# One attention and mixture-of-experts block: another order of the engines' work between the last attention heads and the first feed-forward batch

## The chip, the core and the metric

The kernel runs on one core of a Trainium2 chip. The core has five engines that run their own instruction streams and meet only through semaphores: TensorE (PE, matrix products), VectorE (DVE), ScalarE (ACT), GpSimd (POOL) and SyncE (SP), which here issues every transfer. The metric is the time of one execution in device microseconds; of several runs the median counts.

## What is computed

For each of 8 batch entries of 512 tokens and 256 channels, all in float32:

```python
h = layernorm(x) * (1 + ca) + sa
x = x + ga * attention(h)          # 16 heads of 128, causal softmax, z W_O summed over heads
h = layernorm(x) * (1 + cb) + sb
gate = h Wg + bg                   # 8 logits; weights of the 6 best by softmax, experts 0..5 used
x = x + gb * (sum_n w_n (silu(h Wgate_n + bgate_n) * (h Wup_n + bup_n)) Wdown_n + ...
              + silu(h Ws_up + bs_up) Ws_down + bs_down)
```

The six vectors sa, ca, ga, sb, cb, gb per entry come from a small product at the start.

## The kernel before

**Products.** Each float32 product is made of three passes: both operands are split into a rounded part (`_hi`, written by ScalarE) and a remainder (`_lo`, written by VectorE or GpSimd), and hi*hi, lo*hi, hi*lo are added in PSUM. So behind each product stand an evacuation and a remainder, and TensorE waits on a semaphore for the remainder (`z_split`, `pt_split`, `v_split`, `f_ht_split`).

**Stages.** The first layer runs over all 8 entries, 16 heads each: 128 steps, called heads here. Step h of an entry issues on TensorE the scores of head h, the queries and keys of head h+1, the projection of head h-3 (`project`), the weighted values of head h-2 (`weighted_values`) and, in odd heads, a pair's values. The softmax runs on VectorE (row maximum, reciprocal), ScalarE (exponential) and GpSimd (normalizing). VectorE turns the normalized rows in 32x32 blocks, SyncE stores them to DRAM (`p_dram`) and loads them back turned (`pt_lo`, four transfers); ScalarE rounds these (`round_turned`) and GpSimd writes the remainder (`split_turned`). Each SyncE instruction stands in one queue: first the store, then a wait for it, then the four loads.

The second layer runs over the 8 entries as "batches". In each, TensorE makes two shared products (`shared_up`), six `expert_up` (a gate and an up product each, 12 matmuls), `shared_down` and six `down_product`. Its input, the second hidden input, is x normalized ("centred", `second_apply`), transposed to two chunks (`second_transposes`), evacuated with shift and scale (`second_evacuate`), rounded (`second_round`) and split (`second_split_lo`). Routing follows: `logits` and `logit_transposes` on TensorE, `logits_read`, `logits_turned_read`, `ranks` and `weights` on VectorE, `weight_transposes` on TensorE. The six weights of each token are stored to DRAM (`weights_to_dram`, 12 KB) and loaded to all 128 partitions by two transfers of 768 KB (`weights_spread`, the broadcast); GpSimd multiplies with them (`weigh`), VectorE ends the gated product (`glu`).

**The seam.** The two layers overlap. In the last entry's heads (`last=True`) the second layer's first input, the weights' splits (`up_round`, `down_round`, `up_lo`, `down_lo`) and the first routing are done at the heads that the constants at the top name. Behind the last head each engine runs a `tail()`, an order written out by hand, in which the last heads' remaining steps (heads 13, 14 and 15 of the last entry, `HEADS - 3` to `HEADS - 1`) are mixed with the first batch's products and with the second batch's input. Heads 12 to 15 below are those of the last entry. An engine does its list strictly in order: whatever stands behind a waiting instruction waits too.

PSUM has 8 banks. The second input's two chunks both went through bank 2 (`EARLY`), one after the other, since bank 1 also holds the up half of expert 1.

Of the kernel before, what the change touches and what calls it, by code (L numbers as in the profile page):

```python
# [39 lines left out]
V_BANK = (1, 2)  # L40
# [33 lines left out]
def both_layers(nc, shared, x, wqk_d, wv_d, wo_d, c_d, wmod_d, up_d, down_d, small, small_loads, x1, p_dram, out):  # L74
# [32 lines left out]
    ROUTE = 9  # L107
    LAG = 3
    G_BANK, U_BANK, F_BANK, MISC = (3, 4), (0, 1), (2, 5), (6, 7)
    EARLY = F_BANK[0]  # L110

    W_HI, W_LO, W_HI2, W_RAW = 0, NG, 4 * NG, 5 * NG
    W_COLS = 6 * NG
# [4 lines left out]
    UP_AT = {7: 0, 8: 1, 9: 2, 10: 3, 11: 4, 12: 5, 14: 6}  # L118
    DOWN_LOAD_AT = 11
    DOWN_ORDER = (3, 0, 1, 2)  # L120
    DOWN_HI_AT = {13: (0,), 14: (1,), 15: (2, 3)}
    DOWN_LO_AT = {14: (0,), 15: (1,)}
    ZERO_AT, GATE_WEIGHTS_AT = 9, 10
    LOGITS_AT, WEIGHTS_AT = 12, 14
    SECOND_MEASURE = {12: (0, 1, 2), 13: (3,)}
    PAIR_DONE = 2 * PAIRS * (B - 1)

    w_dram = nc.dram_tensor("w_dram", [B, NE, SEQ], F32).ap()
# [1 line left out]
    with ExitStack() as ctx:  # L130
# [221 lines left out]
        def _(sp):  # L352
# [11 lines left out]

            def step(i, h, b, n, before, first=False, last=False):
                two = h % 2
                if last and h == H - 1:
                    sp.wait_ge(w_staged, HEADS)
                    weights_spread(0)
                sp.wait_ge(blocks_turned, i * len(T_PIECES) + len(T_PIECES))  # L370
                if not first or h >= 2:
                    sp.wait_ge(pt_loaded[two], (b * (H // 2) + h // 2) * QUADS * DMA_INC)
                sp.dma_start(p_dram[two].rearrange("c p n -> p c n"),
                             blocks[:].rearrange("p c s q -> p c (s q)")).then_inc(blocks_stored, DMA_INC)
                sp.wait_ge(blocks_stored, i * DMA_INC + DMA_INC)
                if not first or h >= 2:
                    sp.wait_ge(z_psum, before)
                for c in range(QUADS):
                    sp.dma_start(pt_lo[two][c * Q:(c + 1) * Q].bitcast(F32).rearrange("p r s q -> p r (s q)"),  # L379
                                 p_dram[two, c].rearrange("(r i) n -> i r n", i=Q)).then_inc(pt_loaded[two], DMA_INC)  # L380
                if h == XIN_AT:
                    sp.wait_ge(ln_psum, b * DC + DC)
                    if last:
                        sp.wait_ge(y_free, 2 * DMA_INC)
                    sp.dma_start(xin[:], rows(x1, 0) if last else rows(x, b + 1)).then_inc(x_loaded, DMA_INC)
                if h == STORE_AT:
                    if first:
                        sp.wait_ge(g8_ready, 1)
                    else:
                        sp.wait_ge(x1_ready, b)  # L390
                        sp.dma_start(rows(x1, b - 1), y[:]).then_inc(y_free, DMA_INC)
                    sp.dma_start(xres[:], rows(x, b)).then_inc(xres_loaded, DMA_INC)
                if first:
                    for k in range(CHUNKS):
                        if h == WV_AT[k] + 1:
                            sp.wait_ge(wv_split[k], 1)
                            sp.dma_start(stage[:, k * CHUNK:(k + 1) * CHUNK], wo_d[:, k * CHUNK:(k + 1) * CHUNK])\
                              .then_inc(wo_loaded[k], DMA_INC)
                    if h == H - 1:
                        for k in range(CHUNKS):  # L400
                            sp.wait_ge(wo_split[k], 1)
                        sp.dma_start(stage[:, 0:up_d.shape[1]], up_d).then_inc(up_loaded, DMA_INC)
                if last and h == SECOND_XIN_AT:
                    sp.wait_ge(ln_psum, B * DC + DC)
                    sp.wait_ge(y_free, 3 * DMA_INC)
                    sp.dma_start(xin[:], rows(x1, 1)).then_inc(f_x_loaded, DMA_INC)
                if last and h == DOWN_LOAD_AT:
                    sp.wait_ge(up_split, 4)
                    sp.dma_start(stage[:, 0:(NE + NS) * D], down_d).then_inc(down_loaded, DMA_INC)
                if last and h == WEIGHTS_AT:  # L410
                    weights_to_dram(0)
                if last and h == SMALL_AT:
                    for dst, src in small_loads:
                        sp.dma_start(dst, src).then_inc(small_loaded, DMA_INC)
# [42 lines left out]
        def _(pool):  # L457
# [37 lines left out]
            def step(i, h, b, n, before, first=False, last=False):  # L495
# [17 lines left out]
                    route_constants()  # L513
                if last and h in UP_AT:
                    up_lo(UP_AT[h])
                if last and h == H - 3:
                    second_norm_rstd(1)
                if last:
                    for k in DOWN_LO_AT.get(h, ()):
# [44 lines left out]
                pool.tensor_tensor(y[:], y[:], xres[:], ALU.add).then_inc(y_ready, 1)  # L564

            def tail():
                down_lo(2)
                weigh(0, 0)
                down_lo(3)
                split_turned(HEADS - 1, 1)  # L570
                weigh(0, 1)
                second_split_lo(1)
                weigh(0, 2)
                weigh(0, 3)
                weigh(0, 4)
                second_norm_rstd(2)
# [14 lines left out]
        def _(act):  # L591
# [48 lines left out]
            def step(i, h, b, n, before, first=False, last=False):  # L640
# [14 lines left out]
                    route_rows(0, V_BANK[0])  # L655
                if h == SPLIT_AT - 1:
                    ht_round(b + 1, 1 - n)
                if h >= 1:
                    round_turned(i - 1, b, h - 1)
                elif not first:  # L660
                    round_turned(i - 1, b - 1, H - 1)
                if last and h == H - 1:
                    act.wait_ge(s_psum, 3 * HEADS)
                    for m in range(NS):
                        shared_half(0, m)
                if not first or h >= 2:
                    z_evacuate(i - 2)
                if h % 2:
# [93 lines left out]

            def tail():
                silu(0, 0)
                act.wait_ge(f_ln_psum, 1)
                act.wait_ge(ht_split, B * DC + DC)
                second_evacuate(1, (EARLY, EARLY))
                silu(0, 1)
                act.wait_ge(o_done, O_BEFORE + 13)
                hi(0, 0)  # L770
                second_round(1)
                z_evacuate(HEADS - 2)
                round_turned(HEADS - 1, B - 1, H - 1)
                hi(0, 1)
                silu(0, 2)
                act.wait_ge(v_psum, 2 * PAIRS * B)
                hi(0, 2)
                silu(0, 3)
                z_evacuate(HEADS - 1)
                silu(0, 4)  # L780
                route_exp(1)
                hi(0, 3)
# [33 lines left out]
        def _(dve):  # L816
# [94 lines left out]
            def step(i, h, b, n, before, first=False, last=False):  # L911
# [16 lines left out]
                    ht_rest(b + 1, 1 - n, REST_CHUNK[h])  # L928
                if last and h == GATE_WEIGHTS_AT:
                    gate_weights_split()  # L930
                if last and h in SECOND_MEASURE:
                    second_statistics(1, SECOND_MEASURE[h])
                if last and h == WEIGHTS_AT:
                    dve.wait_ge(f_consts, 5)
                    weights(0)
                if last and h == H - 1:
                    second_apply(1, (0, 1))
                dve.wait_ge(p_exp, i * NT + NT)
                dve.reciprocal(inv_sum[:], row_sum[:]).then_inc(sum_inv, 1)  # L939
                more = not last or h < H - 1  # L940
# [7 lines left out]
                        qk_lo(i + 1, 1)  # L948
                if last and h == LOGITS_AT:
                    logits_read(0, V_BANK[0])  # L950
                    dve.wait_ge(f_consts, 5)
                    logits_turned_read(0, V_BANK[1])
                    ranks(0)
                if not first or h >= 2:
                    z_lo(i - 2)
                if h == GATE_AT and not first:
                    gate_output(b - 1, b * H)
                if h % 2:
# [118 lines left out]
                done.then_inc(f_read, 1)  # L1077

            def tail():
                second_apply(1, (2, 3))  # L1080
                for m in range(NS):
                    shared_lo(0, m)
                glu(0, 0)
                dve.wait_ge(o_done, O_BEFORE + 10)
                biases_split()
                lo(0, 0)
                z_lo(HEADS - 2)
                glu(0, 1)
                lo(0, 1)
                glu(0, 2)  # L1090
                lo(0, 2)
                logits_read(1, EARLY)
                glu(0, 3)
                z_lo(HEADS - 1)
                logits_turned_read(1, EARLY)
                ranks(1)
                glu(0, 4)
                gate_output(B - 1, HEADS)
                dve.wait_ge(acc_gated, B + 1)
# [51 lines left out]
        def _(pe):  # L1151
# [120 lines left out]
            def step(i, h, b, n, before, first=False, last=False):  # L1272
# [21 lines left out]
                if not first or h >= 3:  # L1294
# [2 lines left out]
                    if h == 3:  # L1297
                        pe.wait_ge(acc_gated, b + 1)
                    project(i - 3, (h - 3) % H)
                if last and h == LOGITS_AT:  # L1300
                    logit_transposes(0, V_BANK[1])
                if not first or h >= 2:
                    if h % 2 == 0:
                        pe.wait_ge(v_split, i)
                    weighted_values(i - 2, h % 2)
                if h % 2:
                    if first and h // 2 % (PAIRS // CHUNKS) == 0:
                        pe.wait_ge(wv_split[h // 2 // (PAIRS // CHUNKS)], 1)
# [73 lines left out]

            def tail():
                expert_up(0, 0)
                pe.wait_ge(v_split, HEADS)
                pe.wait_ge(f_ln_ready, 1)
                second_transposes(1, 0, EARLY)
                expert_up(0, 1)
                pe.wait_ge(f_ht32_ready, 1)
                second_transposes(1, 1, EARLY)  # L1390
                project(HEADS - 3, H - 3)
                weighted_values(HEADS - 2, 0)
                expert_up(0, 2)
                pe.wait_ge(f_ht_split, 1)
                logits(1, EARLY)
                expert_up(0, 3)
                project(HEADS - 2, H - 2)
                weighted_values(HEADS - 1, 1)
                logit_transposes(1, EARLY)
                expert_up(0, 4)  # L1400
                project(HEADS - 1, H - 1)
                pe.wait_ge(logit_read, 2)
# [137 lines left out]
```

## Time and profile before

| | us |
|---|---|
| three runs | 1554.93, 1556.0, 1557.15 (median 1556.0) |
| profiled execution, its own time | 1553.21 |
| its span, first to last instruction | 1551.2 |
| TensorE busy | 1516.6 (98%) |
| TensorE weight loads | 1366.5 (88%) |
| GpSimd, VectorE, ScalarE busy | 1040.3, 1034.1, 903.1 |

The profile is of one execution and has an instruction's start, length, what it read and wrote, and what ended the idle time ahead of it. The 2.0 us between the span and the execution's own time lie outside the recorded instructions. TensorE's matmuls are pipelined: one starts before the other's recorded end, so the pace is read from starts. The granted clock is the share of TensorE's full clock: 1.00 is 2.4 GHz, 0.50 is 1.2 GHz.

### The profile page before, as it was taken

How to read it: one execution, taken by the hardware profiler on the slowest of the kernel's cores; microseconds unless marked ns; L12 is line 12 of the kernel's file. 1: busy time of each engine (PE TensorE's matmuls, PEld its weight loads, DVE VectorE, ACT ScalarE, POOL GpSimd, SP SyncE). 2: the span in 40 equal slices, each digit the busy share in tenths (PEclk: the TensorE clock that was granted, in tenths of full speed). 3: DMA queues.
4: the chain of work that ended last, by engine and by line, in shares of the span. 5: the costliest groups of instructions: out<-in, count | busy, mean ns of one | idle time of the engine just before them, and what ended most of it. 6: DMA issues, size and time to landing. Idle time of an engine off the chain costs nothing.

```text
span 1551.2 us, 27518 instructions
## 1 busy us (share of the span) xinstructions
PE 1516.6 (98%) x9432; PEld 1366.5 (88%) x9432; DVE 1034.1 (67%) x2860; ACT 903.1 (58%) x1914; POOL 1040.3 (67%) x1014
## 2 busy tenths in 40 slices
PE   7899999999999999999999999999999979999998
PEld 5789989999999999998999999989998868888887
DVE  5676676667676766676767666766676856666643
ACT  4666656665655665566566666566557654544442
POOL 3897777777777877777777777867787762434332
PEclk9999999999999999999999999999999989999999
DMA  6554545445544454445444544544455442232231
GB/s 257 161 173 137 185 151 164 137 144 155 166 135 138 150 164 146 143 149 164 137 144 150 169 139 143 157 151 136 150 155 160 155 131 82 95 97 82 83 109 42
DMA packets 172429, 220.58 MB, mean 142 GB/s; under 512 B 12330, under 2 KB 168018, under 8 KB 171906
## 3 DMA queue, kind: packets, MB, share of 16 engines
q1 hardware_dynamic: 172290, 218.84, 44.8%
q8 instruction: 74, 1.21, 0.3%
q14 instruction: 65, 0.53, 0.1%
HBM read 126.42 MB, written 92.37 MB: 141 GB/s over the span
## 4 chain that ended last, share of the span: by engine, by line
PE 85%; DVE 4%; DMA 4%; ACT 3%; issue 1%; POOL 1%; SPq 1%; POOLq 0%; DVEq 0%; ACTq 0%
PE psum L1155 83%; DMA p_dram<-blocks 2%; DMA pt_lo<-p_dram 2%; ACT probs L644 1%; DVE blocks L893 1%; SPq L379 1%; PE psum L1164 1%; ACT pt_hi L619 1%; PE psum L1322 0%; DVE kt_lo L848 0%; PE psum L1316 0%; DMA stage<-in_wo 0%; DVE qt_lo L848 0%; DVE xin L833 0%; DVE z_lo L899 0%
## 5 line engine op out<-in xcount | busy, mean ns | idle before, releaser
L499 POOL TENSOR_SCALAR probs<-probs,inv_sum 128x512 f32<-128x512 f32 (+3 forms) x512 | 264.7, 537 | 265.3 <-DVE inv_sum L939 265.3
L486 POOL TENSOR_TENSOR pt_lo<-pt_lo,pt_hi 128x1280 fp32r<-128x1280 f32 x128 | 379.0, 2961 | 29.4 <-ACT pt_hi L619 28.6
L644 ACT ACTIVATE probs<-probs,neg_max 128x512 f32<-128x512 f32 (+3 forms) x512 | 281.8, 552 | 177.5 <-DVE neg_max L917 177.4
L619 ACT ACTIVATE pt_hi<-pt_lo 128x1280 fp32r<-128x1280 f32 x128 | 163.1, 1274 | 144.7 <-DMA pt_lo<-p_dram 144.5
L893 DVE STREAM_TRANSPOSE blocks<-probs 128x384 f32<-128x384 f32 (+2 forms) x640 | 236.6, 415 | 8.8 <-POOL probs L499 7.9
L917 DVE CUSTOM_DVE_ANT_0 probs<-psum,mask 128x512 f32<-128x512 f32 (+3 forms) x512 | 220.6, 485 | 6.4 <-PE psum L1155 5.7
L1155 PE MATMUL psum<-ht_hi,ws_hi 128*128 128x512 f32 x512 | 202.1, 395 | 0.0
L1155 PE MATMUL psum<-ht_lo,ws_hi 128*128 128x512 f32 x512 | 201.8, 394 | 0.0
L1155 PE MATMUL psum<-ht_hi,ws_lo 128*128 128x512 f32 x512 | 201.5, 394 | 0.0
L899 DVE TENSOR_TENSOR z_lo<-psum,z_hi 128x512 fp32r<-128x512 f32 x128 | 88.4, 691 | 154.3 <-ACT z_hi L625 154.0
L1155 PE MATMUL psum<-kt_hi,qt_hi 128*128 128x512 f32 (+3 forms) x512 | 170.6, 333 | 9.0 <-DVE v_lo L963 4.6
L480 POOL TENSOR_TENSOR ws_lo<-wqk,ws_hi 128x512 fp32r<-128x512 f32 x128 | 165.2, 1291 | 19.5 <-POOL ws_hi L478 4.4
L1155 PE MATMUL psum<-pt_lo,v_hi 128*128 128x512 f32 (+3 forms) x512 | 166.0, 324 | 0.0
L1155 PE MATMUL psum<-pt_hi,v_lo 128*128 128x512 f32 (+3 forms) x512 | 165.7, 324 | 0.0
L1155 PE MATMUL psum<-kt_lo,qt_hi 128*128 128x512 f32 (+3 forms) x512 | 165.5, 323 | 0.0
L1155 PE MATMUL psum<-pt_hi,v_hi 128*128 128x512 f32 (+3 forms) x512 | 165.5, 323 | 0.0
L1155 PE MATMUL psum<-kt_hi,qt_lo 128*128 128x512 f32 (+3 forms) x512 | 165.4, 323 | 0.0
L1155 PE MATMUL psum<-wo_hi,z_hi 128*128 128x256 f32 x512 | 144.0, 281 | 0.1
L1155 PE MATMUL psum<-wo_lo,z_hi 128*128 128x256 f32 x512 | 143.2, 280 | 0.0
L1155 PE MATMUL psum<-wo_hi,z_lo 128*128 128x256 f32 x512 | 142.9, 279 | 0.0
L1155 PE MATMUL psum<-wv_hi,ht_hi 128*128 128x256 f32 x512 | 141.8, 277 | 0.0
L1155 PE MATMUL psum<-wv_lo,ht_hi 128*128 128x256 f32 x512 | 141.3, 276 | 0.0
(189 smaller groups left out, 3860.9 us busy)
## 6 DMA issues: line engine op xcount, KB each, us to landing
p_dram<-blocks SPq DMA_DIRECT2D x128, 640.0 KB, 3.1
pt_lo<-p_dram SPq DMA_DIRECT2D x512, 160.0 KB, 3.0
wqk<-w_dram SPq DMA_DIRECT2D x8, 768.0 KB, 5.2
stage<-w_dram SPq DMA_DIRECT2D x8, 768.0 KB, 5.2
xin<-in_x SPq DMA_DIRECT2D x8, 512.0 KB, 4.6
xres<-in_x SPq DMA_DIRECT2D x8, 512.0 KB, 5.3
x_dram<-y SPq DMA_DIRECT2D x8, 512.0 KB, 4.3
xin<-x_dram SPq DMA_DIRECT2D x8, 512.0 KB, 4.3
```

The costliest lines, as they stand in the source:

```text
L379: sp.dma_start(pt_lo[two][c * Q:(c + 1) * Q].bitcast(F32).rearrange("p r s q -> p r (s q)"), p_dram[two, c].rearrange("(r i) n -> i r n", ...
L480: pool.tensor_tensor(ws[1][:], src, ws[0][:], ALU.subtract).then_inc(w_staged, 1)
L486: pool.tensor_tensor(flat[1], flat[1].bitcast(F32), flat[0], ALU.subtract).then_inc(pt_split, 1)
L499: pool.tensor_scalar(row, row, inv_sum[:, t:t + 1], 1.0, ALU.mult, ALU.mult).then_inc(p_norm, 1)
L619: act.activation(pt_hi[h % 2][:].rearrange("p r s q -> p (r s q)"), pt_lo[h % 2][:].bitcast(F32).rearrange("p r s q -> p (r s q)"), ACT.Copy)\
L644: act.activation(row, row, ACT.Exp, bias=neg_max[:, t:t + 1], scale=-1.0, accum_out=row_sum[:, t:t + 1]).then_inc(p_exp, 1)
L893: dve.transpose(blocks[:, :, first:first + 3 * (count - 1) + 1:3, :].rearrange("p c j q -> p j c q"), probs[:, at:at + count * P].rearrang ...
L899: dve.tensor_tensor(z[1][:], psum[:, Z_BANK, :], z[0][:], ALU.subtract).then_inc(z_split, 1)
L917: dve.tensor_tensor_reduce(out=probs[:, tile_at(t):tile_at(t + 1)], in0=psum[:, S_BANK[t], S_COL[t]:S_COL[t] + width], in1=mask[:, SEQ - w ...
L1155: last = pe.matmul(out, stationary(s), moving(m), start=start and n == 0, stop=stop and n == len(PASSES) - 1, skip_group_check=skip)
L1164: last = pe.transpose(psum[:, banks[c], t * P:(t + 1) * P], xin[:, t, c * P:(c + 1) * P], ident[:])
```

## The change

No arithmetic is added or taken away. The order changes on all five engines.

- SyncE: the 12 KB of weights are stored at the start of head 14, ahead of its store of blocks; the broadcast is issued in head 14 between the store of its blocks and their four loads, and not in head 15.
- VectorE: all statistics of the second input are taken in head 12 (three tiles there and one in head 13 before); tiles 0 and 1 are centred in head 13 and tiles 2 and 3 in head 15 (before: 0 and 1 in head 15, 2 and 3 at the tail's start). `z_lo` of head 10 goes between the two reads of the logits, ahead of `ranks`. The tail has another order.
- GpSimd: the second input's `second_norm_rstd` follows head 12, and not head 13; `weigh(0, 0)` is the tail's first call, and two `down_lo` go behind `weigh(0, 2)`.
- ScalarE: in head 15 the two shared halves come ahead of `round_turned` of head 14; two `down_round` move from head 15 to the tail; in the tail the second input is evacuated and rounded as one piece, with `round_turned` of head 15 between.
- TensorE: in head 12 the logit transposes follow the weighted values of head 10; in the tail the projection of head 13 comes right behind `expert_up(0, 0)`, then both chunks of transposes into banks 2 and 1, then the weighted values of head 14.

```diff
     G_BANK, U_BANK, F_BANK, MISC = (3, 4), (0, 1), (2, 5), (6, 7)
-    EARLY = F_BANK[0]
+    EARLY = (F_BANK[0], U_BANK[1])
 
...
     DOWN_ORDER = (3, 0, 1, 2)
-    DOWN_HI_AT = {13: (0,), 14: (1,), 15: (2, 3)}
+    DOWN_HI_AT = {13: (0,), 14: (1,)}
     DOWN_LO_AT = {14: (0,), 15: (1,)}
...
     LOGITS_AT, WEIGHTS_AT = 12, 14
-    SECOND_MEASURE = {12: (0, 1, 2), 13: (3,)}
+    SECOND_MEASURE_AT = 12
+    SECOND_CENTER = {13: (0, 1), 15: (2, 3)}
     PAIR_DONE = 2 * PAIRS * (B - 1)
...
                 two = h % 2
-                if last and h == H - 1:
-                    sp.wait_ge(w_staged, HEADS)
-                    weights_spread(0)
+                if last and h == WEIGHTS_AT:
+                    weights_to_dram(0)
                 sp.wait_ge(blocks_turned, i * len(T_PIECES) + len(T_PIECES))
...
                 sp.wait_ge(blocks_stored, i * DMA_INC + DMA_INC)
+                if last and h == WEIGHTS_AT:
+                    sp.wait_ge(w_staged, HEADS)
+                    weights_spread(0)
                 if not first or h >= 2:
...
                     sp.dma_start(stage[:, 0:(NE + NS) * D], down_d).then_inc(down_loaded, DMA_INC)
-                if last and h == WEIGHTS_AT:
-                    weights_to_dram(0)
                 if last and h == SMALL_AT:
...
                     up_lo(UP_AT[h])
-                if last and h == H - 3:
+                if last and h == SECOND_MEASURE_AT:
                     second_norm_rstd(1)
...
             def tail():
+                weigh(0, 0)
+                split_turned(HEADS - 1, 1)
+                second_split_lo(1)
+                weigh(0, 1)
+                weigh(0, 2)
                 down_lo(2)
-                weigh(0, 0)
                 down_lo(3)
-                split_turned(HEADS - 1, 1)
-                weigh(0, 1)
-                second_split_lo(1)
-                weigh(0, 2)
                 weigh(0, 3)
...
                     ht_round(b + 1, 1 - n)
+                if last and h == H - 1:
+                    act.wait_ge(s_psum, 3 * HEADS)
+                    for m in range(NS):
+                        shared_half(0, m)
                 if h >= 1:
...
                     round_turned(i - 1, b - 1, H - 1)
-                if last and h == H - 1:
-                    act.wait_ge(s_psum, 3 * HEADS)
-                    for m in range(NS):
-                        shared_half(0, m)
                 if not first or h >= 2:
...
                 silu(0, 0)
-                act.wait_ge(f_ln_psum, 1)
-                act.wait_ge(ht_split, B * DC + DC)
-                second_evacuate(1, (EARLY, EARLY))
-                silu(0, 1)
+                second_evacuate(1, EARLY)
+                round_turned(HEADS - 1, B - 1, H - 1)
+                second_round(1)
+                z_evacuate(HEADS - 2)
                 act.wait_ge(o_done, O_BEFORE + 13)
                 hi(0, 0)
-                second_round(1)
-                z_evacuate(HEADS - 2)
-                round_turned(HEADS - 1, B - 1, H - 1)
+                silu(0, 1)
+                down_round(2)
+                silu(0, 2)
                 hi(0, 1)
-                silu(0, 2)
+                down_round(3)
                 act.wait_ge(v_psum, 2 * PAIRS * B)
                 hi(0, 2)
+                z_evacuate(HEADS - 1)
                 silu(0, 3)
-                z_evacuate(HEADS - 1)
                 silu(0, 4)
...
                     gate_weights_split()
-                if last and h in SECOND_MEASURE:
-                    second_statistics(1, SECOND_MEASURE[h])
+                if last and h == SECOND_MEASURE_AT:
+                    second_statistics(1)
+                if last and h in SECOND_CENTER:
+                    second_apply(1, SECOND_CENTER[h])
                 if last and h == WEIGHTS_AT:
...
                     weights(0)
-                if last and h == H - 1:
-                    second_apply(1, (0, 1))
                 dve.wait_ge(p_exp, i * NT + NT)
...
                     logits_read(0, V_BANK[0])
+                if not first or h >= 2:
+                    z_lo(i - 2)
+                if last and h == LOGITS_AT:
                     dve.wait_ge(f_consts, 5)
...
                     ranks(0)
-                if not first or h >= 2:
-                    z_lo(i - 2)
                 if h == GATE_AT and not first:
...
             def tail():
-                second_apply(1, (2, 3))
                 for m in range(NS):
...
                 biases_split()
+                z_lo(HEADS - 2)
                 lo(0, 0)
-                z_lo(HEADS - 2)
                 glu(0, 1)
...
                 glu(0, 2)
+                logits_read(1, EARLY[0])
                 lo(0, 2)
-                logits_read(1, EARLY)
+                z_lo(HEADS - 1)
+                logits_turned_read(1, EARLY[0])
+                ranks(1)
                 glu(0, 3)
-                z_lo(HEADS - 1)
-                logits_turned_read(1, EARLY)
-                ranks(1)
                 glu(0, 4)
...
                     project(i - 3, (h - 3) % H)
-                if last and h == LOGITS_AT:
-                    logit_transposes(0, V_BANK[1])
                 if not first or h >= 2:
...
                     weighted_values(i - 2, h % 2)
+                if last and h == LOGITS_AT:
+                    logit_transposes(0, V_BANK[1])
                 if h % 2:
...
                 expert_up(0, 0)
+                project(HEADS - 3, H - 3)
                 pe.wait_ge(v_split, HEADS)
                 pe.wait_ge(f_ln_ready, 1)
-                second_transposes(1, 0, EARLY)
+                for c in range(DC):
+                    second_transposes(1, c, EARLY[c])
+                weighted_values(HEADS - 2, 0)
+                pe.wait_ge(f_ht32_ready, DC)
                 expert_up(0, 1)
-                pe.wait_ge(f_ht32_ready, 1)
-                second_transposes(1, 1, EARLY)
-                project(HEADS - 3, H - 3)
-                weighted_values(HEADS - 2, 0)
                 expert_up(0, 2)
+                project(HEADS - 2, H - 2)
                 pe.wait_ge(f_ht_split, 1)
-                logits(1, EARLY)
+                logits(1, EARLY[0])
+                weighted_values(HEADS - 1, 1)
                 expert_up(0, 3)
-                project(HEADS - 2, H - 2)
-                weighted_values(HEADS - 1, 1)
-                logit_transposes(1, EARLY)
+                logit_transposes(1, EARLY[0])
                 expert_up(0, 4)
```

## Rows read from the trace of the kernel before

**Rows 1.** TensorE's timeline, tail: start us, us, instruction, [idle before <- what ended it].

```profile
1257.63 0.40 PE L1155 MATMUL psum<-ht_hi,wv_lo 128*128 128x512 f32 x1
...
1261.67 1.09 PE L1316 MATMUL psum<-ident,xin 128*128 128x128 f32 x4 [3.65 <-DVE xin L981]
...
1270.23 0.40 PE L1155 MATMUL psum<-ht_hi,wv_hi 128*128 128x512 f32 x1
...
1272.77 0.39 PE L1155 MATMUL psum<-ht_hi,wv_lo 128*128 128x512 f32 x1
...
1278.80 0.80 PE L1322 MATMUL psum<-ht_hi,wo_hi 128*128 128x512 f32 x1 [5.65 <-POOL ht_lo L554]
```

**Rows 2.** Two stretches: length, engines' busy us (instructions), granted clock, DMA share, GB/s.

```profile
1261.60:1265.10 3.50, 3.43 (x10) 2.90 (x11) 3.43 (x6) 0.78 (x1) 1.06 (x1) 0.51 0.70 185
...
1278.80:1282.20 3.40, 3.40 (x8) 2.72 (x9) 1.41 (x3) 0.63 (x1) 1.63 (x1) 0.51 0.00 0
```

**Rows 3.** Timeline of VectorE in head 15 and the tail.

```profile
1247.42 1.73 DVE L981 TENSOR_SCALAR xin<-xin,f_mv,f_rstd 128x256 f32<-128x256 f32 x2
...
1257.31 0.69 DVE L899 TENSOR_TENSOR z_lo<-psum,z_hi 128x512 fp32r<-128x512 f32 x1 [4.46 <-ACT z_hi L625]
```

**Rows 4.** Timeline of GpSimd in head 12 and in the tail.

```profile
1221.70 2.92 POOL L486 TENSOR_TENSOR pt_lo<-pt_lo,pt_hi 128x1280 fp32r<-128x1280 f32 x1
...
1276.40 2.35 POOL L554 TENSOR_TENSOR ht_lo<-ht,ht_hi 128x1024 fp32r<-128x1024 f32 x1
```

**Rows 5.** SyncE queue's timeline, heads 14 and 15: start, issue time, transfer.

```profile
1243.86 0.38 SPq L373 DMA_DIRECT2D p_dram<-blocks  x1
...
1247.06 1.73 SPq L379 DMA_DIRECT2D pt_lo<-p_dram  x4
...
1251.56 0.82 SPq L426 DMA_DIRECT2D wqk<-w_dram  x2
...
1252.87 0.37 SPq L373 DMA_DIRECT2D p_dram<-blocks  x1
...
1260.53 1.75 SPq L379 DMA_DIRECT2D pt_lo<-p_dram  x4
```

**Rows 6.** Timeline of ScalarE in head 15.

```profile
1251.60 1.28 ACT L619 ACTIVATE pt_hi<-pt_lo 128x1280 fp32r<-128x1280 f32 x1 [2.80 <-DMA pt_lo<-p_dram]
...
1252.90 1.28 ACT L731 ACT_TABLE_LOAD   x1
...
1256.70 0.58 ACT L625 ACTIVATE z_hi<-psum 128x512 fp32r<-128x512 f32 x1
```

**Rows 7.** Chain that ended last, one piece: start, duration, what, count.

```profile
1267.10 3.31 PE psum L1155 x24
```

**Rows 8.** Timeline of TensorE in heads 12 and 14.

```profile
1221.52 0.42 PE L1329 MATMUL psum<-ident,wqk 16*128 16x16 f32 x4 [1.37 <-DVE wqk L1002]
...
1236.52 0.44 PE L1155 MATMUL psum<-kt_hi,qt_hi 128*128 128x384 f32 x1 [0.61 <-DVE v_lo L963]
```

**Rows 9.** Timeline of VectorE in heads 12 and 13.

```profile
1215.94 1.07 DVE L970 BATCH_NORM_STATS2 f_stats<-xin 128x6 f32<-128x256 f32 x3
...
1217.35 0.18 DVE L939 RECIPROCAL inv_sum<-row_sum 128x4 f32<-128x4 f32 x1 [0.34 <-ACT probs L644]
...
1222.30 2.37 DVE L1011 TENSOR_TENSOR f_logit<-f_logit 128x32 f32<-128x32 f32 x1
...
1230.38 0.42 DVE L970 BATCH_NORM_STATS2 f_stats<-xin 128x6 f32<-128x256 f32 x1
...
1231.25 0.17 DVE L976 TENSOR_SCALAR f_mv<-f_mv 128x4 f32<-128x4 f32 x1
```

**Rows 10.** Timeline of TensorE near the start: two short waits.

```profile
24.17 0.47 PE L1155 MATMUL psum<-kt_hi,qt_hi 128*128 128x512 f32 x1 [1.50 <-DVE kt_lo L848]
...
53.60 0.69 PE L1155 MATMUL psum<-kt_hi,qt_hi 128*128 128x384 f32 x1 [1.33 <-ACT gates L686]
```

**Rows 11.** Granted clock right behind the second of these waits.

```profile
54.00:56.00 2.00, 2.00 (x9) 2.00 (x9) 0.39 (x1) 0.73 (x3) 1.95 (x1) 0.50 0.55 159
```

## The prediction, made before the changed kernel ran

> **What bounds the kernel now.** I read the slices of the page first: TensorE is busy in nearly every slice, and only those around 1250 to 1300 us fall short, two of them with a lower granted clock. The list of what TensorE waited for has its two longest waits of the second half there, one on VectorE's centred second input (L1316) and one on GpSimd's split of the hidden input (L1322). So the stretch from head 15 to the first feed-forward products was read instruction by instruction, engine by engine.
>
> In it, expert_up(0, 0) ends its last matmul at 1257.63 + 0.23 = 1257.86 (0.23 is the pace of twelve such matmuls, 2.54 us over 11 starts, first and last in [rows 1]). The next thing, the transposes of the hidden input, starts at 1261.67: **3.8** us idle. Then the twelve matmuls of expert_up(0, 2) end at 1272.77 + 0.23 = 1273.00 and the logits start at 1278.80: **5.8** us idle [rows 1]. Behind each wait the granted clock stands at 0.51, that is mostly at 1.2 GHz, half of 2.4: the ten instructions behind the first take 3.43 us, the eight behind the second 3.40 us [rows 2], so half of each, **1.7** and **1.7**, is lost. Together 3.8 + 1.7 + 5.8 + 1.7 = **13.0** us. Everything behind is TensorE's own work, back to back, to the end, and what other engines do there starts from TensorE's products. So a shift of this stretch is a shift of the end, one for one.
>
> **The change, part by part.**
>
> *Centring.* The transposes waited because tiles 2 and 3 were centred in the tail, after the values' remainders. Now tiles 0 and 1 are centred in head 13 and tiles 2 and 3 in head 15, at the place where tiles 0 and 1 were (1247.42 + 1.73 = 1249.15 [rows 3]). That is 8 us ahead of their use, so the 3.8 us wait on this is gone, with its clock loss of 1.7.
>
> *One evacuation in the place of two rounds.* The two chunks of transposes go to two banks, one behind the other, and not with a product between them; ScalarE evacuates both, then rounds. GpSimd's split (2.35 us [rows 4]) thus starts after split_turned of head 15, not after that and two others. Before, ScalarE took up head 15's rounding last of all, and everything behind it on GpSimd was late. This takes the 5.8 + 1.7 away, provided head 15's blocks arrive in time (checked below).
>
> *The broadcast, which is the cost.* SyncE now issues the two broadcast loads (768 KB each) in head 14, ahead of the four loads of head 14's turned blocks, where they were behind them. Alone, a store of 640 KB landed 1247.06 - 1243.86 = 3.20 us after its issue; head 15's store, issued 1252.87 - 1251.56 = 1.31 us behind the broadcast, landed after 1260.53 - 1252.87 = 7.66 us, 4.46 later [rows 5]. The broadcast thus holds the queue for 1.31 + 4.46 = 5.8 us from its issue. Head 14's loads, alone, were used 1251.60 - 1247.06 = 4.54 us after their issue began [rows 5, 6]. Behind a broadcast issued at 1247.06 they land between 1247.06 + 5.8 + 3.2 = 1256.1 (they move as a store does, their issue hidden) and 1247.06 + 5.8 + 4.54 = 1257.4 (nothing hidden). I take the middle, L = **1256.7**, 5.1 us later than before.
>
> What is queued behind it: on ScalarE, round_turned(14), then z_evacuate(13), then two value evacuations. The two shared halves, moved ahead, take from 1252.90 to 1256.70 in the old trace, table load included [rows 6]; now they run while the load is under way, at no cost as long as L is later than some 1252.7. Then come 1.28 us of rounding, 0.61 from z_evacuate's start to z_lo's (1257.31 - 1256.70), and 0.69 of z_lo [rows 3, 6], and project(13), now the first thing behind expert_up(0, 0), may start: L + 2.58 = 1259.3. TensorE is there at 1257.86, so a new wait of **1.4** us appears (0.8 to 2.1 for the two bounds of L).
>
> *Does anything else in the new tail wait?* project and weighted_values take 3.3 us as a pair [rows 7], an expert_up 12 x 0.23 = 2.8. weighted_values(14) follows the project and eight transposes, at about 1261.5; it needs GpSimd's split, L + 1.28 + 2.92 [rows 4, 6] and little more: about 1261.1. Covered by 0.4. Head 15's store goes behind head 14's loads; its own loads start near 1258.5 and land near 1263.0 (4.54 as before). Rounding, split_turned (2.92) and second_split_lo (2.35) end at 1263.0 + 1.28 + 2.92 + 2.35 = 1269.6. TensorE by then has weighted_values(14), expert_up(0, 1), expert_up(0, 2) and project(14): 1261.5 + 3.3 + 5.6 = 1270.4. Covered by 0.8; if that cover goes, the rest is paid one for one at the logits. The moved down_round, down_lo, logits_read and z_lo calls end microseconds before shared_down and the later products need them, so I put them at nothing.
>
> *Heads 12 to 14.* TensorE waited 1.37 us for logits_read before the logit transposes; they now follow weighted_values(10), and that wait goes [rows 8]. But this doesn't reach the end: in head 14 TensorE waited 0.61 us for VectorE's value remainders [rows 8], so VectorE sets the pace there. Its chain: tile 3's statistics and the aggregation (1230.38 to 1231.25 + 0.17, 1.04 us) move to head 12, ahead of the reciprocal, which had 0.34 us of slack: 0.7 later [rows 9]. GpSimd runs off that reciprocal, so its split of head 11, which ends at 1221.70 + 2.92 = 1224.62 [rows 4], also ends 0.7 later. The first small addition of ranks took 2.37 us and ended at 1224.67 [rows 9], right with that split: it was held until GpSimd was done, and will be held 0.7 longer. In return z_lo(10), 0.69 as in [rows 3], no longer follows ranks. Net: a loss of about 0.0 to 0.1; I take **0.1**. Centring in head 13 stands where the 1.04 us of statistics stood, in the shadow of the exponentials; as 1.73 [rows 3] it costs up to 0.7. Bounds for this stretch: a loss of 0.7 + 0.7 = 1.4, a gain of 1.37 + 0.61 = 2.0.
>
> The Trainium skill, "SBUF — State Buffer", section "Who interferes with whom", says that a VectorE instruction with two SBUF inputs and a GpSimd instruction that reads SBUF lock each other out for a whole instruction. The 2.37 us against 0.18 for another small operation [rows 9] agrees. By the lock the stretch loses 0.1; without it, ranks would end up to 2.2 earlier and the stretch gain the 2.0.
>
> **The sum.** 13.0 - 1.4 - 0.1, and 0.1 for the restart behind the new wait: **11.4** us less. The profiled execution took 1553.21 us (span 1551.2); it becomes 1541.8. The median of the three runs is 1556.0, 2.8 above the profiled one, and becomes **1544.6**.
>
> **The rivals.**
>
> *The clock falls in the new wait.* Near the start a wait of 1.50 us was followed by a full-speed matmul (0.47 us for 512 columns), one of 1.33 us by a slow one (0.69 for 384, against 0.44 in [rows 8]) with the granted clock at 0.50 behind it [rows 10, 11]. So 1.4 can go either way; it costs 1.7: 1546.3. The Trainium skill, "TensorE: Matmul & The Clock Gate", section "What's actually happening", says the gate follows recent activity by a watch that runs freely, not started by the kernel; by that rule the outcome depends on the phase, and the sum would be 11.4 or 9.7.
>
> *The broadcast is not felt.* If the loads share the queue rather than follow, L is 1252.4 or so and no wait appears: 13.0 - 0.1 = 12.9, 1543.1. Against it: the 4.46 us of the store.
>
> *VectorE's chain gains.* If ranks isn't held, 11.4 + 2.0: 1542.5.
>
> *Late landing.* If head 14's loads land only with head 15's store, 2 us or more later (1258.9), the wait is 3.6 and the clock falls: 13.0 - 3.6 - 1.7 - 0.2 = 7.5, 1548.5.
>
> *Slower, or the same.* The same mechanism at its extreme: the wait on L eats all when (L + 2.58 - 1257.86) + 1.7 = 13.0 - 0.2, L = 1266.4; beyond that the change is slower by each further microsecond. The broadcast would have to hold the queue for 5.8 + 9.7 = 15.5 us. Its place on the queue speaks for it, the store's 7.66 us against it.
>
> **How the numbers follow.** Forecast 0.46, clock falls 0.22, broadcast not felt 0.10, VectorE gains 0.08, late landing 0.09, same or slower 0.05. Predicted 1544.6. The range runs from the VectorE case, less a microsecond for the spread of the runs shown (1554.9 to 1557.2), 1541.5, to the late landing plus the same, 1549.5. 0.2% is 3.1 us, about what a measurement of this kernel can tell from no change. Every case but the last is beyond it: faster 0.95, within 0.02, slower 0.03.
>
> **What would show it.** Right: TensorE no longer waits on centring or on the hidden split; its one wait in the tail, before project(13), is 0.8 to 2.1 us and ends with z_lo; ScalarE takes head 14's rounding up near 1256.7 after waiting for the load; the second routing's weight transposes start about 11.4 us earlier; and head 15's scores start when they did. Wrong: a wait at the logits or on weighted_values(14) longer than 0.5 us, a lower clock behind project(13), or heads 12 to 14 moved by more than a microsecond.

## The result, and the profile after

Seven runs of the changed kernel gave a median of 1550.6 us (1548.1 to 1552.5) against 1555.0 for seven of the kernel before; the ratio of the runs, 0.9967 [0.9957, 0.9976], is 5.1 us less [3.7, 6.7], and the difference of the two medians is 4.4. The forecast was 11.4 less. The change is faster, by less than half of what was forecast, and the time lies above the range.

The two profiled executions differ by less (span 1551.2 and 1550.3), because the one of after was already 5.9 us late when it came to head 12 of the last entry, in code that the change doesn't touch. So all readings below are of the *seam*: from the first exponential of head 12 to the second routing's weight transposes (the first start of that line, L1336 to L1341 by kernel).

| kernel | head 12 starts at | heads 12 to 15 | head 15 to weight transposes | seam | ratio to before |
|---|---|---|---|---|---|
| before | 1215.02 | 31.49 | 54.68 | 86.17 | |
| changed | 1220.91 | 31.42 | 47.81 | 79.23 | 0.9967 [0.9957, 0.9976] |
| e1, changed again | 1216.93 | 32.94 | 47.54 | 80.48 | 0.9957 [0.9944, 0.9971] |
| e2, z_lo first | 1216.98 | 31.42 | 43.45 | 74.87 | 0.9938 [0.9925, 0.9950] |
| e3, biases in head 15 | 1215.82 | 31.37 | 43.32 | 74.69 | 0.9925 [0.9912, 0.9937] |
| e4, e3 with the broadcast back | 1219.30 | 31.38 | 48.84 | 80.22 | 0.9957 [0.9944, 0.9969] |
| e5, e3, evacuations first | 1213.31 | 31.44 | 43.22 | 74.66 | 0.9923 [0.9908, 0.9938] |
| e6, e3, head 12 undone | 1218.32 | 32.03 | 43.17 | 75.20 | 0.9934 [0.9920, 0.9948] |
| e7, before, centring alone | 1213.28 | 32.37 | 51.16 | 83.53 | 0.9982 [0.9971, 0.9993] |
| e8, e4, rounding late | 1216.13 | 31.42 | 49.35 | 80.77 | 0.9956 [0.9942, 0.9970] |

The seam of the changed kernel is 6.9 us shorter. The part behind the seam is as long as before: 1301.19 to 1551.2 and 1300.14 to 1550.3, 250.0 and 250.2.

SyncE's queue after, to set beside [rows 5]: the broadcast now stands between head 14's store and its loads.

```profile
1252.80 0.82 SPq L427 DMA_DIRECT2D wqk<-w_dram  x2
1253.67 2.28 SPq L382 DMA_DIRECT2D pt_lo<-p_dram  x4
1258.69 0.38 SPq L373 DMA_DIRECT2D p_dram<-blocks  x1
1263.98 1.73 SPq L382 DMA_DIRECT2D pt_lo<-p_dram  x4
```

ScalarE after, to set beside [rows 6]: head 14's rounding, z_evacuate(13), and later head 15's rounding and z_evacuate(14).

```profile
1262.35 1.27 ACT L620 ACTIVATE pt_hi<-pt_lo 128x1280 fp32r<-128x1280 f32 x1 [3.82 <-DMA pt_lo<-p_dram]
1263.53 0.58 ACT L626 ACTIVATE z_hi<-psum 128x512 fp32r<-128x512 f32 x1
...
1268.60 1.27 ACT L620 ACTIVATE pt_hi<-pt_lo 128x1280 fp32r<-128x1280 f32 x1
...
1270.73 0.58 ACT L626 ACTIVATE z_hi<-psum 128x512 fp32r<-128x512 f32 x1
```

Head 14's rounding starts 1262.35 - 1252.80 = 9.55 us after the broadcast's issue. The forecast had 9.64 (1256.7 - 1247.06). TensorE after, to set beside [rows 1]:

```profile
1263.45 0.40 PE L1156 MATMUL psum<-ht_hi,wv_lo 128*128 128x512 f32 x1
1264.89 0.38 PE L1156 MATMUL psum<-wo_hi,z_hi 128*128 128x256 f32 x1 [1.03 <-DVE z_lo L900]
...
1274.49 0.39 PE L1156 MATMUL psum<-ht_hi,wv_lo 128*128 128x512 f32 x1
1277.78 0.38 PE L1156 MATMUL psum<-wo_hi,z_hi 128*128 128x256 f32 x1 [2.91 <-DVE z_lo L900]
...
1281.52 0.40 PE L1323 MATMUL psum<-ht_lo,wo_hi 128*128 128x512 f32 x1
```

TensorE's table of two stretches after, behind its two waits, to set beside [rows 2] (the last three columns: granted clock, DMA share, GB/s):

```profile
1264.00:1268.00 4.00, 3.11 (x24) 2.98 (x25) 3.86 (x5) 2.62 (x6) 4.00 (x2) 1.00 0.61 164
1278.00:1281.50 3.50, 3.50 (x15) 3.24 (x15) 2.70 (x4) 1.16 (x3) 2.73 (x3) 0.52 0.00 0
```

The waits on xin (L1316) and on the hidden split (L1322) of [rows 1] are gone. The wait before project(13) is 1264.89 - 1263.68 = 1.2 us (1.4 forecast), with the clock at 1.00 behind it. But there is a second wait that the forecast had not: project(14), the projection of head 14, starts at 1277.78, 3.06 us behind the pace (1274.49 + 0.23), on z_lo(14), VectorE's remainder of head 14's weighted values, with the clock at 0.52 behind. From there to 1281.52, twelve projections and three logits take 3.74 us; at the full pace (0.118 and 0.23) 2.11: another 1.6. VectorE's timeline of the changed kernel says why:

```profile
1270.24 0.75 DVE L1062 SCALAR_TENSOR_TENSOR wqk<-psum,b_up,wqk 128x512 f32<-128x512 f32 x1 [1.28 <-POOL wqk L560]
1270.91 2.30 DVE L996 CAST wo_lo<-b_raw 40x256 fp32r<-40x256 f32 x1
1273.24 2.37 DVE L998 CAST wo_lo<-wo_lo 32x256 fp32r<-32x256 f32 x1
1275.64 1.37 DVE L999 TENSOR_TENSOR wo_lo<-b_raw,wo_lo 8x256 fp32r<-8x256 f32 x1
1277.04 0.69 DVE L900 TENSOR_TENSOR z_lo<-psum,z_hi 128x512 fp32r<-128x512 f32 x1
```

And GpSimd's, beside it:

```profile
1270.08 2.98 POOL L487 TENSOR_TENSOR pt_lo<-pt_lo,pt_hi 128x1280 fp32r<-128x1280 f32 x1
1273.01 2.46 POOL L555 TENSOR_TENSOR ht_lo<-ht,ht_hi 128x1024 fp32r<-128x1024 f32 x1
1275.43 2.71 POOL L560 TENSOR_TENSOR wqk<-wqk 128x512 f32<-128x512 f32 x2
```

ScalarE had z_hi ready at 1270.73 + 0.58 = 1271.3. z_lo(14) started at 1277.04, because the three small instructions of biases_split (L996 to L999, which split the experts' biases) stand ahead of it and took 2.30, 2.37 and 1.37 us, 6.0 in all. The first ends at 1273.21, right behind GpSimd's split (1273.06); the second at 1275.61, behind the hidden input's (1275.47). In the kernel before, the same three took 0.27, 0.28 and 0.41 us:

```profile
1264.40 0.27 DVE L994 CAST wo_lo<-b_raw 40x256 fp32r<-40x256 f32 x1
1264.71 0.28 DVE L996 CAST wo_lo<-wo_lo 32x256 fp32r<-32x256 f32 x1
1265.02 0.41 DVE L997 TENSOR_TENSOR wo_lo<-b_raw,wo_lo 8x256 fp32r<-8x256 f32 x1
```

GpSimd was idle beside them, from 1262.66 to 1272.34:

```profile
1261.34 1.32 POOL L537 TENSOR_TENSOR wo_lo<-stage,wo_hi 128x512 fp32r<-128x512 f32 x1
1272.34 2.89 POOL L486 TENSOR_TENSOR pt_lo<-pt_lo,pt_hi 128x1280 fp32r<-128x1280 f32 x1 [9.67 <-ACT pt_hi L619]
```

### The profile page after: what moved, and what is told of

Its sections match the earlier page's. It is cut to its first block, busy times and chain, and to the rows that moved or that the text cites. A ratio compares the mean times of both kernels' runs of the same rounds, so it can differ in the third digit from the quotient of the medians.

```text
span 1550.3 us, 27516 instructions
## 1 busy us (share of the span) xinstructions
PE 1517.4 (98%) x9432; PEld 1367.2 (88%) x9432; DVE 1035.1 (67%) x2860; ACT 901.6 (58%) x1914; POOL 1038.9 (67%) x1014
## 3 DMA queue, kind: packets, MB, share of 16 engines
q8 instruction: 74, 1.21, 0.3%
## 4 chain that ended last, share of the span: by engine, by line
PE 86%; DMA 4%; DVE 4%; ACT 3%; issue 1%; SPq 1%; POOL 0%; POOLq 0%; DVEq 0%
PE psum L1156 83%; DMA p_dram<-blocks 2%; DMA pt_lo<-p_dram 2%; ACT probs L645 1%; DVE blocks L894 1%; SPq L382 1%; ACT pt_hi L620 1%; PE psum L1165 1%; PE psum L1323 1%; DVE kt_lo L849 0%; DMA stage<-in_wo 0%; DVE qt_lo L849 0%; PE psum L1317 0%; DVE z_lo L900 0%; ACT qt_hi L615 0%
```

## The experiments

**e1: the changed kernel again.** No edit.

> The changed kernel as it is, once more. The seam (from head 12's first exponential of the last entry to the second routing's weight transposes) was 86.17 us before and 79.38 after, 6.8 less, but the profiled execution of after came to that seam 5.9 us later. Theory A: how late the kernel comes to the seam differs from execution to execution and has nothing to do with the change; then the seam is again 79.4 +- 0.5 while the exponential's start lies anywhere from 1215 to 1221. Theory B: the change itself makes the start 5.9 us later in every execution; then it starts at 1221 again. The median is 1549 to 1552 in both.

Head 12 starts at 1216.93, and over all ten executions anywhere from 1213.3 to 1220.9, for either order of the seam: theory A. The seam itself, 80.48, is longer than 79.4 +- 0.5 (the changed kernel's 79.38 in the expectation is 79.23 by the table). From head 15 on it is the same (47.54 against 47.81); heads 12 to 15 took 1.5 us more than expected. There TensorE has two short waits in head 14, of 0.8 and 1.2 us, in both executions of this kernel; the granted clock fell behind them in one and not in the other. The changed kernel's row of the table by stretches:

```profile
1242.30:1246.00 3.70, 3.70 (x20) 3.29 (x21) 3.45 (x17) 2.52 (x9) 2.57 (x1) 1.00 0.59 200
```

The same stretch of e1, counted from the start of its head 12:

```profile
1238.30:1242.00 3.70, 3.69 (x13) 3.33 (x14) 3.11 (x14) 2.29 (x8) 2.56 (x1) 0.57 0.58 199
```

The same pair of waits stands in the profiles of e2, e3, e4, e5 and e8, with the clock at 1.00 behind it: it fell in one of seven.

**e2: z_lo(14) ahead of the biases.**

```diff
 glu(0, 0)
+z_lo(HEADS - 2)
 dve.wait_ge(o_done, O_BEFORE + 10)
 biases_split()
-z_lo(HEADS - 2)
 lo(0, 0)
```

> The changed kernel with z_lo(14) ahead of biases_split on VectorE. Theory A: the biases' three small instructions (6.0 us here, 1.0 before) were held by GpSimd's work, and z_lo(14) behind them made TensorE wait 2.9 us and lose 1.65 to the clock; then project(14) waits no longer, seam 74.8, some 4.6 us less than the changed kernel, median about 1546.0; the biases still take 4 to 6 us but nobody waits. Theory B: VectorE is late anyway, since glu(0, 0) waits for weigh(0, 0), and another wait (hidden split or glu(0, 1)) takes over: gain under 1.5, median 1549 or more.

VectorE in e2:

```profile
1267.39 0.69 DVE L900 TENSOR_TENSOR z_lo<-psum,z_hi 128x512 fp32r<-128x512 f32 x1 [0.30 <-ACT z_hi L626]
1268.00 1.29 DVE L996 CAST wo_lo<-b_raw 40x256 fp32r<-40x256 f32 x1
1269.32 2.39 DVE L998 CAST wo_lo<-wo_lo 32x256 fp32r<-32x256 f32 x1
1271.74 1.41 DVE L999 TENSOR_TENSOR wo_lo<-b_raw,wo_lo 8x256 fp32r<-8x256 f32 x1
```

From the list of TensorE's waits in e2 (total us, times, longest), the only one on z_lo, before project(13):

```profile
PE psum L1156 <- DVE z_lo L900: 1.1, 1, 1.1
```

The biases still take 1.29 + 2.39 + 1.41 = 5.1 us, the first two again ending right behind GpSimd's instructions (1269.14 and 1271.57), but nobody waits for them: project(14) has no wait, the seam is 74.87, 4.4 shorter than the changed kernel's. Theory A.

**e3: the biases in head 15.**

```diff
 # VectorE, step, behind the turning of the blocks
+if last and h == H - 1:
+    dve.wait_ge(o_done, O_BEFORE + 10)
+    biases_split()
 # VectorE, tail
-dve.wait_ge(o_done, O_BEFORE + 10)
-biases_split()
 z_lo(HEADS - 2)
```

> The changed kernel with biases_split moved into head 15, behind the turning of the blocks, where VectorE and GpSimd are both idle for some 5 us. Theory A (held by GpSimd's work): the three instructions take about 1.0 us there, as before the change, and the seam is 74.8 or a few tenths less, median about 1546.0. Theory B (these instructions are slow by themselves behind the new order, whoever runs): they take 4 to 6 us there too.

GpSimd in e3, which has nothing to do from 1251.03 + 2.05 = 1253.08 to 1258.81:

```profile
1251.03 2.05 POOL L500 TENSOR_SCALAR probs<-probs,inv_sum 128x512 f32<-128x512 f32 x4
1258.81 2.94 POOL L487 TENSOR_TENSOR pt_lo<-pt_lo,pt_hi 128x1280 fp32r<-128x1280 f32 x1 [5.73 <-ACT pt_hi L620]
```

VectorE in e3, in that gap:

```profile
1253.50 0.24 DVE L999 CAST wo_lo<-b_raw 40x256 fp32r<-40x256 f32 x1
1253.77 0.28 DVE L1001 CAST wo_lo<-wo_lo 32x256 fp32r<-32x256 f32 x1
1254.09 0.41 DVE L1002 TENSOR_TENSOR wo_lo<-b_raw,wo_lo 8x256 fp32r<-8x256 f32 x1
...
1266.38 0.69 DVE L900 TENSOR_TENSOR z_lo<-psum,z_hi 128x512 fp32r<-128x512 f32 x1 [0.34 <-ACT z_hi L626]
```

The same three instructions take 0.24 + 0.28 + 0.41 = 0.9 us. Theory A, and with it the seam is 74.69. Its ratio, 0.9925 [0.9912, 0.9937], is below the changed kernel's in both of its measurements: 1543.2 us, 11.7 less than before by the ratio.

**e4: e3 with the broadcast back in head 15** (and the 12 KB store ahead of it at its old place).

```diff
-if last and h == WEIGHTS_AT:
-    weights_to_dram(0)
+if last and h == H - 1:
+    sp.wait_ge(w_staged, HEADS)
+    weights_spread(0)
 sp.wait_ge(blocks_turned, ...)
 ...
 sp.wait_ge(blocks_stored, ...)
-if last and h == WEIGHTS_AT:
-    sp.wait_ge(w_staged, HEADS)
-    weights_spread(0)
 ...   # four loads
+if last and h == WEIGHTS_AT:
+    weights_to_dram(0)
```

> As the kernel with the biases in head 15, and the broadcast back at its old place in head 15. Theory A (the broadcast holds head 14's loads back by 5 us): head 14's rounding starts about 4.5 us after its loads' issue instead of 8.7, the wait before project(13) (1.2 us) is gone; but head 15's store and loads now land behind the broadcast, their rounding about 2 us later, and a wait of about 1 us at the logits takes its place: within 0.7 us of the kernel with the biases in head 15. Theory B (the broadcast's place costs the 1.2 us and nothing comes back): 1.2 us less than that kernel.

Neither theory: 5.5 us more than e3. SyncE's queue in e4:

```profile
1255.87 0.82 SPq L427 DMA_DIRECT2D wqk<-w_dram  x2
1257.06 0.37 SPq L374 DMA_DIRECT2D p_dram<-blocks  x1
1266.43 1.74 SPq L380 DMA_DIRECT2D pt_lo<-p_dram  x4
```

ScalarE in e4:

```profile
1271.41 1.27 ACT L620 ACTIVATE pt_hi<-pt_lo 128x1280 fp32r<-128x1280 f32 x1 [5.88 <-DMA pt_lo<-p_dram]
...
1273.54 0.58 ACT L626 ACTIVATE z_hi<-psum 128x512 fp32r<-128x512 f32 x1
```

TensorE in e4:

```profile
1274.89 0.39 PE L1157 MATMUL psum<-wo_hi,z_hi 128*128 128x256 f32 x1 [2.97 <-DVE z_lo L900]
...
1278.54 0.50 PE L1324 MATMUL psum<-ht_hi,wo_hi 128*128 128x512 f32 x1 [1.97 <-POOL ht_lo L555]
```

TensorE's wait before project(13) is gone, as both theories had it. But head 15's store, right behind the broadcast, lands after 1266.43 - 1257.06 = 9.4 us, and head 15's rounding starts at 1271.41, 14.4 us after the store's issue; I had expected some 2 us more than with the broadcast ahead. In the changed kernel it starts at most 1268.60 - 1258.69 = 9.9 us after. project(14) and the logits then wait 2.97 and 1.97 us. These two waits less the 1.21 of e3's make 3.7 of the 5.5 us; the rest goes with the clock, which stood at 0.74 on average from 1278.0 to 1282.0. In this tail, with the biases in head 15, the broadcast's earlier place isn't a cost of 1.2 us but a gain of 5.5.

**e5: e3, and on ScalarE in head 15 the evacuations ahead of round_turned(14).**

```diff
+late = last and h == H - 1
-if h >= 1:
+if h >= 1 and not late:
     round_turned(i - 1, b, h - 1)
 ...   # z_evacuate(i - 2) and the two value evacuations
+if late:
+    round_turned(i - 1, b, h - 1)
```

> As the kernel with the biases in head 15, and on ScalarE in head 15 z_evacuate(13) and the two value evacuations come ahead of round_turned(14), which waits for the load. Theory A (the wait of 1.2 us before project(13) is only this queue's order; the split of head 14 is the next thing late): that wait goes, and one of about 0.9 appears at weighted_values(14): seam 74.2 to 74.4 against 74.7, no difference in the time that can be measured. Theory B (nothing else is late): seam 73.5.

TensorE in e5:

```profile
1259.45 0.50 PE L1160 MATMUL psum<-pt_hi,v_hi 128*128 128x512 f32 x1 [0.89 <-POOL pt_lo L487]
```

TensorE's timeline in e5 has the wait of 0.89 us where theory A had it, and none before project(13). So the waits are theory A's. The seam, 74.66, is the same as e3's and above the 74.2 to 74.4 that theory A put: the 0.3 us between the two waits doesn't show in it, and why stays open. Behind the seam, a wait on the third input's centring grew from 0.30 to 0.55 us.

**e6: e3 with head 12's order undone** (logit transposes ahead of weighted_values(10), z_lo(10) behind ranks).

> As the kernel with the biases in head 15, and head 12's order as before: logit transposes ahead of the weighted values of head 10, z_lo(10) behind ranks. Theory A (VectorE's chain sets the pace of heads 12 to 14): TensorE waits about 1.4 in head 12 again and about 1.2 in place of 2.0 in head 14, and head 13's maxima start 0.6 later: heads 12 to 15 take 32.0 in place of 31.4, seam 75.3. Theory B (TensorE sets it): 1.4 us more, seam 76.1.

From the list of TensorE's waits in e6 (total us, times, longest):

```profile
PE psum L1331 <- DVE wqk L1007: 1.9, 1, 1.9
...
PE psum L1157 <- DVE v_lo L968: 0.7, 1, 0.7
```

Heads 12 to 15 took 32.03 and the seam 75.20: theory A in the times. The single waits are 1.9 and 0.7 us where 1.4 and 1.2 were expected, the same 2.6 in all. The waits moved from head 14 to head 12, and VectorE's 0.66 us (32.03 against e3's 31.37) is what counts.

**e7: the kernel before with statistics and centring moved** (and on GpSimd the second_norm_rstd that follows the statistics), nothing else.

```diff
-    SECOND_MEASURE = {12: (0, 1, 2), 13: (3,)}
+    SECOND_MEASURE_AT = 12
+    SECOND_CENTER = {13: (0, 1), 15: (2, 3)}
 # with the calls in step and tail that go with them
```

> The kernel before with one part alone: statistics in head 12, centring in heads 13 and 15. Theory A (the parts add up): the first wait, 3.8 us, shrinks to about 1.4, now on the values' remainders, which end at 1259.2, and the clock doesn't fall behind it or falls as before: 2.4 to 4.1 us less, seam 82.1 to 83.8. Theory B (the second wait, on the hidden split, is what counts, and it grows by what the first loses, since head 15's rounding is bound elsewhere): seam 86 +- 0.5, no change.

TensorE in e7:

```profile
1258.18 0.66 PE L1316 MATMUL psum<-ident,xin 128*128 128x128 f32 x4 [1.01 <-DVE v_lo L964]
...
1273.74 0.80 PE L1322 MATMUL psum<-ht_hi,wo_hi 128*128 128x512 f32 x1 [5.65 <-POOL ht_lo L555]
```

The first wait of [rows 1] shrinks from 3.65 to 1.01, now on the values' remainders; the second is 5.65 as before. The seam is 83.53, 2.6 shorter: theory A, in that the second wait doesn't grow by what the first loses. From head 15 on the gain is 3.5; heads 12 to 15 lost 0.9, with the clock at 0.54 behind a wait of 1.87 us in head 12 (in e6 the same wait was followed by 1.00). That all parts of the change add up isn't shown by this one.

**e8: e4, with round_turned(15) behind second_round and z_evacuate(14) on ScalarE.**

```diff
 second_evacuate(1, EARLY)
-round_turned(HEADS - 1, B - 1, H - 1)
 second_round(1)
 z_evacuate(HEADS - 2)
+round_turned(HEADS - 1, B - 1, H - 1)
```

> As the kernel with the broadcast back in head 15 (seam 80.2), and on ScalarE's tail second_round and z_evacuate(14) come ahead of round_turned(15). Theory A (what cost 5.5 us there is that head 15's blocks land late, behind the broadcast, and the hidden input's split stands behind head 15's split on GpSimd): the wait of 3.0 before project(14) goes, but the one at the logits grows by as much, to about 5: seam 80 +- 0.7. Theory B (it is only ScalarE's order that made project(14) late): seam 76 to 77.

TensorE in e8:

```profile
1275.16 0.80 PE L1324 MATMUL psum<-ht_hi,wo_hi 128*128 128x512 f32 x1 [4.95 <-POOL ht_lo L555]
```

The wait before project(14) is gone and the one at the logits has grown to 4.95; the seam is 80.77, at the upper end of 80 +- 0.7. Theory A: what e4 lost hangs on the landing of head 15's blocks, not on ScalarE's order.

## Why the prediction was wrong

**The step that failed** is the last sentence of the part that asks whether anything else in the new tail waits: "The moved down_round, down_lo, logits_read and z_lo calls end microseconds before shared_down and the later products need them, so I put them at nothing." For z_lo(14) this is wrong. It still stands behind biases_split, and project(14), which needs it, was moved ahead of the logits, so the product that needs it comes sooner than shared_down. The term was not nothing but 3.06 of waiting and 1.6 of clock, 4.7 us; e2 and e3, which take only this away, shorten the seam by 4.4 and 4.5.

The forecast doesn't name biases_split, which took 1.0 us before, with GpSimd idle beside it. The change itself brought GpSimd's work forward into one unbroken run, in which the biases now stand (three instructions from 1270.08 on, each starting as the last ends). That VectorE is held by GpSimd was in the prediction, for the first addition of ranks in head 12 [rows 9]; it wasn't asked for the tail. The Trainium skill, "SBUF — State Buffer", section "Who interferes with whom", names as the ones that contend with GpSimd casts and copies in VectorE's two-port modes and, where GpSimd reads SBUF, instructions with two SBUF inputs. The runs agree: biases_split, two casts and one subtraction of two SBUF inputs, took 0.9 us with GpSimd idle, 6.0 and 5.1 with GpSimd at work. Whether the two casts ran in a two-port mode the traces don't show.

**What held.** The 13.0 us of [rows 1, 2] are no longer there. Landing of head 14's loads: 9.64 forecast, 9.55 measured. The wait before project(13): 1.4 forecast, 1.2 measured. Heads 12 to 14: 0.1 lost forecast, 0.07 gained measured, the 1.37 us of head 12 returning as 0.8 and 1.2 in head 14. The logits' cover held: in e3, where project(14) no longer waits, there is no wait there. The first addition of ranks was held as forecast: in the changed kernel it ended at 1231.08, GpSimd's split at 1231.03. Summed with the missed term, 13.0 - 1.2 - 4.7 = 7.1, against 6.9 in the seam. Without that term, e3's 11.5 of seam and 11.7 of time stand against the 11.4 forecast. None of the signs that the forecast named for being wrong stands in the profile of the result: the miss came at project(14), which was not on its list. One small slip in its working: VectorE's rival comes to 1556.0 - 13.4 = 1542.6, not 1542.5.

**What else was told wrong.** The broadcast's new place was called the cost. Its wait of 1.2 us is real, but e4 and e8 show that in this tail the place is a gain of 5.5: what stands behind the broadcast comes late, and the blocks of head 15 are worse to be late with than those of head 14. The 5.8 + 1.7 us were put down to the evacuation in one piece, provided head 15's blocks arrive in time; that they do is the broadcast's move. Without it the evacuation leaves 2.97 and 1.97 us of waits (e4) or 4.95 (e8). The broadcast's move without the evacuation was not run.

**The clock's rival** was placed at project(13), and the clock didn't fall there in the profiles taken. It did fall behind the 2.9 us, and in one profile of seven behind the short pair in head 14, at 1.5 us. A longer wait doesn't settle it either: in e4, behind the 2.97 us before project(14), the clock was still at 1.00 from 1275.0 to 1278.0, and it fell only behind the next wait. The Trainium skill's page "TensorE: Matmul & The Clock Gate", section "What's actually happening", has the watch run freely of the kernel; that the same two waits end either way, in e1 and in the profile of the result, agrees.

The timed gain, 5.1 [3.7, 6.7], is a little under the seam's 6.9; with the clock's fall of e1 the seam gains 5.7. The changed kernel timed again, in e1, gained 6.7 [4.5, 8.7]. How often that fall occurs in the timed runs was not measured.

## What to carry to other kernels

When an order is rewritten to bring one engine's work forward, price the instructions that it can hold up against their new neighbours, not by their old length: beside GpSimd's run, a VectorE instruction of 0.28 us became 2.37 us. Put small set-up work (here the biases) where both are idle, not ahead of a remainder that TensorE is about to need. And before calling a transfer's place a cost, ask what stands behind it in the old place.

## What the runs showed of the hardware that was not expected

- Three VectorE instructions of 40, 32 and 8 partitions took 0.9 us with GpSimd idle and 6.0 us beside its unbroken run: each took about as long as one GpSimd instruction (2.30, 2.37 and 1.37 beside 2.98, 2.46 and half of 2.71).
- A store of 640 KB landed 3.2 us after its issue alone, and 7.7 [rows 5] and 9.4 us (e4) behind two broadcasts of 768 KB.
- Executions come to the same point, ahead of which their code does the same, up to 7.6 us apart (head 12 from 1213.3 to 1220.9 in ten profiles; the changed kernel alone 1216.9 and 1220.9); differences of a few microseconds between two profiled executions are to be read between two points of the program, not from the start.
